# Two graph layers and a routed feed-forward: edge sums kept by blocks of 128 nodes instead of by groups of 20 chunks

### What does this kernel compute?

```python
def _rgcn_layer(x, W, self_w, b, src, dst, edge_type, num_nodes):
    xW = jnp.einsum('ni,rio->rno', x, W)
    msg = xW[edge_type, src]
    agg = jax.ops.segment_sum(msg, dst, num_segments=num_nodes)
    return agg + x @ self_w + b

def _L0_gnn_ref(x, ...):
    h = jax.nn.relu(_rgcn_layer(x, W1, self_w1, b1, src, dst, edge_type, N_NODES))
    return _rgcn_layer(h, W2, self_w2, b2, src, dst, edge_type, N_NODES)

def _L0_ffn_ref(h, ...):            # D = 256, F = 1024, E = 8 experts
    logits = x @ gate_w + gate_b
    probs = jax.nn.softmax(logits, axis=-1)
    idx = jnp.argmax(probs, axis=-1)
    prb = jnp.take_along_axis(probs, idx[:, None], axis=1)[:, 0]
    one_hot = jax.nn.one_hot(idx, E, dtype=jnp.float32)
    pos = (jnp.cumsum(one_hot, axis=0) * one_hot).sum(-1).astype(jnp.int32) - 1
    kept = pos < C                  # C = ceil(1.25 * T / E)
    buf = jnp.zeros((E, C, D)).at[idx, pos_safe].set(x, mode='drop')
    hmid = jax.nn.relu(jnp.einsum('ecd,edf->ecf', buf, w1) + b1[:, None, :])
    ybuf = jnp.einsum('ecf,efd->ecd', hmid, w2) + b2[:, None, :]
    y_tok = ybuf[idx, pos_g] * (prb * kept)[:, None]
    return jnp.nan_to_num(y_tok, nan=0.0, posinf=10000.0, neginf=-10000.0)

x = x + _L0_gnn_ref(_layernorm(x), ...)
x = x + _L0_ffn_ref(_layernorm(x)[None], ...)[0]
```

### What was edited?

The sums no longer belong to a group of chunks but to fixed blocks of 128 nodes. One buffer holds three blocks (384 nodes, used as a ring, with 14 columns past its end that are folded back onto its start). A block is complete 4 chunks after its nominal 16; then 16 products follow over the next 14 chunks, in which the block's sums are the stationary operand and 256 weight columns move, so that a product's result comes out as rows. The self product and the bias (a product with one row of ones) are put into the same PSUM bank ahead of them. The last two blocks close at chunks 306 and 313. Each block's rows are evicted at once: in layer 1 through a ReLU and a table write of that block alone, in layer 2 by an addition to x and a plain write to `out`. In layer 2 the blocks are normed, gated, ranked and given their slots in four batches (6, 6, 4 and 4 blocks), with the steps of the first three put between chunks; the last batch comes after the last chunk. GpSimd scatters 20 blocks as before, but no longer writes 20 blocks to `out`. The loops over groups on TensorE and VectorE are written out as 313 chunks. The gathers, the chunk sums, their additions and the experts keep their form. Inputs that do not fit the fixed blocks take a slower path of many passes, which this input does not take.

```diff
+HELD = 3
+SPAN = HELD * P
+WIDE = SPAN + WIN
+PER_BLOCK = P * E // N // P
+LATE, EARLY = 4, 10
+W_STEPS = R * H
+BATCHES = ((0, 6), (6, 12), (12, 16), (16, 20))
-W_STEPS = R * H * H
...
+def closes(b):
+    return CHUNKS if b == NK - 1 else (NK - 1) * PER_BLOCK + 2 if b == NK - 2 else (b + 1) * PER_BLOCK + LATE
...
+def w_steps_after(b, u):
+    first, slots = closes(b) + 2, STEPS_OF if b < NK - 2 else 8
+    done = lambda v: min(W_STEPS, max(0, -(-(v - first) * W_STEPS // slots)))
+    return range(done(u), done(u + 1))
...
 @block.sync
+            for b in range(NK):
+                sp.wait_ge(L[0]["evicted"], b + 1)
+                sp.dma_start(block_rows(table[1], b), f_rows[0:rows_of(b), b, :]).then_inc(L[1]["table_in"], 16)
...
+            for b in range(NK):
+                sp.wait_ge(L[1]["evicted"], b + 1)
+                sp.dma_start(block_rows(out, b), x_rows[0:rows_of(b), b, :]).then_inc(over_out, 16)
...
 @block.gpsimd
+                for c in range(CHUNKS):
+                    if c == 0:
+                        pool.wait_ge(src_ready, 1)
+                        pool.wait_ge(S["table_in"], (6 if l == 0 else NK) * 16)
...
+                    gather(l, c)
...
+            for j, (k0, k1) in enumerate(BATCHES):
+                pool.wait_ge(slots_ready, j + 1)
+                for k in range(k0, k1):
+                    pool.indirect_dma_start(disp, ..., rows[0:rows_of(k), k, :], ...).then_inc(disp_in, 16)
-            for k in range(NK):
-                pool.indirect_dma_start(out, ..., x_rows[0:held, k, :], ...).then_inc(over_out, 16)
...
 @block.scalar
+            def relu_rows(S, b, nth=0):
+                act.wait_ge(S["w_done"], nth * NK + b + 1)
+                nc.scalar.activation(f_rows[:, b, :], block_sum[b % 2], ACT.Relu).then_inc(S["evicted"], 1)
+            def clear(S, b):
+                act.wait_ge(S["w_done"], b + 1)
+                nc.scalar.activation(accum[:, :, :, held(b)]..., zeros[...], ACT.Copy).then_inc(S["zeroed"], 1)
...
 @block.tensor
+            def self_step(S, l, b, nth=0):
+                for h in range(H):
+                    nc.tensor.matmul(block_sum[b % 2], turned_rows[:, b % 2, h, :], weights[l][:, h, R, :],
+                                     start=(h == 0), stop=False)
+                nc.tensor.matmul(block_sum[b % 2], ones[0:1, 0:P], gnn_bias[:, l, :], start=False, stop=False)
+            def weight_step(S, l, b, w):
+                if w == 0:
+                    pe.wait_ge(S["added"], closes(b))
+                    if b and b % HELD == 0:
+                        pe.wait_ge(S["folded"], b // HELD)
+                r, h = w // H, w % H
+                ins = nc.tensor.matmul(block_sum[b % 2], accum[:, h, r, held(b)], weights[l][:, h, r, :],
+                                       start=False, stop=(w == W_STEPS - 1))
-                    ins = nc.tensor.matmul(bank[2 + ho][:, 0:GROUP_WIN], weights[l][:, h, r, ho * 128:(ho + 1) * 128],
-                                           accum[:, bass.ds(at, GROUP_WIN)], ...)
...
+                for c in range(CHUNKS):
+                    pe.wait_ge(S["slot"][c % RING], (c // RING + 1) * 16)
+                    pe.wait_ge(S["hot"], c + 1)
+                    if c >= SUMS:
+                        pe.wait_ge(S["added"], c + 1 - SUMS)
+                    sum_chunk(S, c, c % RING)
+                    for b in range(NK):
+                        if c == turn_after(b): ... turn(S, b)
+                        if c == self_after(b): ... self_step(S, l, b)
+                        for w in w_steps_after(b, c):
+                            weight_step(S, l, b, w)
...
+                for b in range(NK - 2, NK):
+                    for u in range(CHUNKS, CHUNKS + 2 * PER_BLOCK):
+                        for w in w_steps_after(b, u):
+                            weight_step(S, l, b, w)
+                if l == 1:
+                    route(LATE_BATCH)
-                res = cols[1 - l]
-                pe.wait_ge(S["complete"], 1)
-                for i in range(NK // 2):
-                    ... four transposes of res, last.then_inc(S["back"], 1)
...
 @block.vector
+                    add_chunk(c, accum[:, :, :, bass.ds(offs[c % OFFSETS], WIN)]).then_inc(S["added"], 1)
+                    if c + HOTS < CHUNKS:
+                        one_hot(S, c + HOTS, c)
+                    for b in range(HELD - 1, NK, HELD):
+                        if c == closes(b) - 1:
+                            fold(S)
+                    if l == 1:
+                        for b in range(NK - 2):
+                            if c == finish_after(b) + 2:
+                                add_block(S, b)
+                        for j in EARLY_BATCHES:
+                            for step in routing_steps(j):
+                                if c == routing_chunk(j, step):
+                                    route(j, step)
+                if l == 1:
+                    for b in range(NK - 2, NK):
+                        add_block(S, b)
+                    for step in routing_steps(LATE_BATCH):
+                        route(LATE_BATCH, step)
```

More of the change, by code:

```diff
@@ L64, with opens, turn_after, self_after @@
 NAN_INF_TO = 10000.0
-def w_steps_after(u, count):
-    first, slots = 1, count - 3
-    done = lambda v: min(W_STEPS, max(0, (v - first) * W_STEPS // slots))
-    return range(done(u), done(u + 1))
+assert CAP <= SLOTS and RING % CLAIM == 0 and HOTS < LAST_CHUNKS and NK == BATCHES[-1][1]
+assert (CHUNKS - 1) % EDGE_TILES == 0 and EDGE_ROWS < 128 and PER_BLOCK * P * N == P * E
+def closes(b):
+    return CHUNKS if b == NK - 1 else (NK - 1) * PER_BLOCK + 2 if b == NK - 2 else (b + 1) * PER_BLOCK + LATE
+def opens(b):
+    return (b - HELD) * PER_BLOCK + 2 * PER_BLOCK + EARLY
+def turn_after(b):
+    return min(b * PER_BLOCK + 8, CHUNKS - 5)
+def self_after(b):
+    return min(b * PER_BLOCK + 12, CHUNKS - 2)
+def w_steps_after(b, u):
+    first, slots = closes(b) + 2, STEPS_OF if b < NK - 2 else 8
+    done = lambda v: min(W_STEPS, max(0, -(-(v - first) * W_STEPS // slots)))
+    return range(done(u), done(u + 1))
+def finish_after(b):
+    return closes(b) + PER_BLOCK
+def batch_at(j):
+    return finish_after(BATCHES[j][1] - 1) + 2
+def gated_at(j):
+    return batch_at(j) + 9 + BATCHES[j][1] - BATCHES[j][0]
+EARLY_BATCHES = range(len(BATCHES) - 1)
+LATE_BATCH = len(BATCHES) - 1
+assert all(gated_at(j) + 14 < CHUNKS for j in EARLY_BATCHES)
+assert all(finish_after(b) < opens(b + HELD) for b in range(NK - HELD))
+def routing_chunk(j, step):
+    a, g, rows = batch_at(j), gated_at(j), BATCHES[j][1] - BATCHES[j][0]
+    before = (a + 1, a + 1, a + 2, a + 4, a + 4, a + 5)
+    after = (g, g + 1, g + 3, g + 4, g + 5, g + 6, g + 7, g + 8, g + 11, g + 12, g + 13, g + 14)
+    return (before + tuple(a + 6 + i for i in range(rows)) + after)[step]
+def routing_steps(j):
+    return range(18 + BATCHES[j][1] - BATCHES[j][0])
 def build(nc, io, out):
@@ L381, in _ @@
-            normalise(1)
+            at = PER_BLOCK - LATE
+            pool.tensor_copy(bound[:, 0, :], bound_i[:, 0, at:at + CHUNKS])
+            at = PER_BLOCK - EARLY
+            pool.tensor_copy(bound[:, 1, :], bound_i[:, 0, at:at + CHUNKS])
+            at = HELD * PER_BLOCK - LATE
+            pool.tensor_copy(bound[:, 2, :], bound_i[:, 1, at:at + CHUNKS])
+            pool.drain()
+            pool.memset(bound[:, 0, closes(NK - 2):], float(NK * P))
+            pool.drain().then_inc(consts, 1)
@@ new lines, in _, with gather @@
+            pool.wait_ge(norm_ready, 1)
+            for k in POOL_ROWS:
+                pool.tensor_scalar(f_rows[:, k, :], x_rows[:, k, :], mean[0][:, k:k + 1], inv_std[0][:, k:k + 1],
+                                   ALU.subtract, ALU.mult).then_inc(rows_ready_p, 1)
+            def gather(l, c):
+                pool.indirect_dma_start(
+                    ring[:, c % RING, :], None, table[l],
+                    bass.IndirectOffsetOnAxis(ap=src_rows[:, c:c + 1], axis=0),
+                ).then_inc(L[l]["slot"][c % RING], 16)
@@ new lines, in _ @@
+                passes = passes_of(pool)
+                with pool.If(passes > 1):
+                    with pool.Fori(1, passes) as k:
+                        for c in range(CHUNKS):
+                            if c % CLAIM == 0:
+                                taken = min(c + CLAIM, CHUNKS) - RING if c >= RING else 0
+                                pool.wait_ge(S["summed"], k * CHUNKS + taken)
+                                pool.sem_inc(S["claimed"], 1)
+                            gather(l, c)
+                    pool.wait_ge(again[l]["rows_out"], NK * 16)
+                    if l == 1:
+                        pool.wait_ge(slots_ready, 2 * len(BATCHES))
@@ L533, in split_w1, with route @@
+            def route(j, nth=0):
+                square_root(j, nth)
+                for k in range(*BATCHES[j]):
+                    take_normed(k, nth)
+                exponentials(j, nth)
```

(146 more changed lines are left out.)

906 lines of the change are left out of this document (398 added, 508 removed).

### What did one profiled run look like?

How to read it: one execution, slowest core, us unless ns; L and a number is a source line. 1 busy time by engine, 2 the same in 40 slices (tenths; PEclk the granted TensorE clock), 3 DMA queues, 4 the chain that set the end, 5 groups by cost and what they waited for, 6 DMA issues and landing times.

```text
span 1115.8 us, 20373 instructions
## 1 busy us (share of the span) xinstructions
PE 935.1 (84%) x5846; PEld 840.7 (75%) x5846; DVE 595.4 (53%) x1707; ACT 214.3 (19%) x262; POOL 685.2 (61%) x722
## 2 busy tenths in 40 slices
PE   3698889989888887999998899999999802999992
PEld 3478788878877877959877778778788802999992
DVE  6545555545544441346654454544552650799993
ACT  4120100000011000221001100000001101657560
POOL 2677777777777771377777777777774147423132
PEclk9798989999999999699999999999999755999996
DMA  8335544444444442633333333333332023464630
GB/s 267 101 107 163 150 145 120 119 118 121 120 120 131 122 118 60 215 104 104 105 106 104 104 107 104 103 106 106 103 105 66 2 82 110 140 201 123 210 90 18
DMA packets 69718, 131.12 MB, mean 118 GB/s; under 512 B 17287, under 2 KB 44336, under 8 KB 69675
## 3 DMA queue, kind: packets, MB, share of 16 engines
q0 software_dynamic: 34272, 88.00, 27.1%
q1 hardware_dynamic: 35040, 42.13, 12.3%
q10 hardware_dynamic: 363, 0.48, 0.2%
HBM read 113.09 MB, written 22.48 MB: 121 GB/s over the span
## 4 chain that ended last, share of the span: by engine, by line
PE 66%; POOL 11%; DMA 10%; issue 8%; DVE 2%; DVEq 1%; ACT 0%; SPq 0%; POOLq 0%; ACTq 0%
PE bank L698 23%; PE bank L680 22%; POOL ring L398 9%; DMA ring<-table,src_rows 8%; PE bank L777 4%; PE bank L778 4%; PE bank L779 4%; PE bank L663 3%; PE bank L637 3%; POOL dispatched L412 1%; PE bank L762 1%; DMA rows<-in_x 1%; DVE accum L997 1%; PE bank L801 1%; PE bank L786 1%
## 5 line engine op out<-in xcount | busy, mean ns | idle before, releaser
L398 POOL DMA_INDIRECT ring<-table,src_rows x626 | 593.5, 948 | 235.2 <-issue 173.3
L698 PE MATMUL bank<-hot,ring 128*128 128x112 f32 x2504 | 418.3, 295 | 75.1 <-DMA ring<-table,src_rows 40.6
L698 PEld LDWEIGHTS bank<-hot,ring 128*128 128x128 f32 x2504 | 352.3, 200 | 150.9 <-issue 81.5
L997 DVE TENSOR_TENSOR accum<-bank,accum 128x224 f32 x626 | 245.6, 392 | 369.2 <-PE bank L698 323.1
L680 PE MATMUL bank<-accum,weights 128*128 (+1 forms) x2048 | 408.3, 324 | 2.6 <-DVE accum L997 2.1
L680 PEld LDWEIGHTS bank<-accum,weights 128*128 128x128 f32 x2048 | 319.9, 197 | 3.7 <-DVE accum L997 2.5
L476 ACT ACTIVATE accum<-empty_rows 128x2816 f32 (+1 forms) x34 | 86.7, 2550 | 637.9 <-PE bank L680 637.8
L988 DVE TENSOR_SCALAR hot<-key_iota,key 128x112 f32<-128x112 f32 x626 | 181.1, 292 | 0.2
L428 POOL DMA_INDIRECT out<-y_out,slot_info x32 | 35.9, 1121 | 107.4 <-DVE y_out L1188 100.4
L1007 DVE TENSOR_TENSOR cols<-bank,cols 128x176 f32 x64 | 21.9, 342 | 51.9 <-issue 34.6
L777 PE MATMUL bank<-slot_hi,w_hi 128*128 128x392 f32 x128 | 44.6, 348 | 1.2 <-DVE slot_lo L1194 1.2
(11 more groups left out here) (169 smaller groups left out, 628.0 us busy)
## 6 DMA issues: line engine op xcount, KB each, us to landing
w_raw<-in_L_ffn_w SPq DMA_DIRECT2D x16, 1024.0 KB, 6.7
ring<-table,src_rows POOLq DMA_INDIRECT x626, 2.8
dispatched<-empty_rows SPq DMA_DIRECT2D x16, 393.5 KB
weights<-in_L_gnn_W SPq DMA_DIRECT2D x4, 1024.0 KB, 7.1
table<-rows SPq DMA_DIRECT2D x8, 512.0 KB
slot_rows<-dispatched SPq DMA_DIRECT2D x8, 392.0 KB
slot_res<-dispatched SPq DMA_DIRECT2D x8, 392.0 KB
rows<-in_x SPq DMA_DIRECT2D x3, 640.0 KB, 7.1
```

Of the source, the lines that this page charges most:

```text
L398: pool.indirect_dma_start(ring[:, c % RING, :], None, table[l], bass.IndirectOffsetOnAxis(ap=src_rows[:, c:c + 1], axis=0),).then_inc(S["s ...
L698: last = nc.tensor.matmul(chunk_sum[u % SUMS][:, h, :], ring[:, q, h * 128:(h + 1) * 128], hot[:, u % HOTS, :], start=True, stop=True)
L997: V.tensor_tensor(at, chunk_sum[u % SUMS].rearrange("c h (r n) -> c h r n", r=R), at, ALU.add)\
```

### What were the times without the change?

| | us |
|---|---|
| median of 3 timed runs | 1116.78 |
| the profiled execution | 1117.59 |
| its span | 1115.8 |
| PE busy | 935.1 (84%) |
| PEld (weight loads) busy | 840.7 (75%) |
| POOL busy | 685.2 (61%) |
| DVE busy | 595.4 (53%) |
| ACT busy | 214.3 (19%) |
| gathers, 626 on POOL | 593.5 busy |
| type weight products on PE (L680) | 408.3 busy |
| chunk sums on PE (L698) | 418.3 busy |
| granted TensorE clock, whole span | 0.918 |

### Faster or slower?

The edit saved 4.7% of the run time.

The changed kernel takes 1064.02 us (median of 4 runs, 1061.06 to 1066.86) against 1116.89 us before (four runs here; the three of the table ahead of the prediction have 1116.78), a ratio of 0.9527 with a 95% interval of 0.9499 to 0.9555. It is 53 us faster; 1053 us was forecast, with a range of 1042 to 1070 us. The profiled execution is the fastest of the four (1061.06 us, span 1059.3 us).

A forecast was written before the change was run, and what follows sets the result against it. The prediction took GpSimd's gathers to bind inside the layers, so only the two gaps gain: 1116.8 - 16 (between the layers) - 48 (behind layer 2) = 1053 us, range 1042 to 1070; faster 0.94, the same 0.01, slower 0.05.

The forecast's parts named there:

- The gathers bind inside the layers: Inside both layers: GpSimd's gathers set the pace, 1.25 us a chunk, unchanged, so savings on PE there bring nothing.
- TensorE stays below the gathers: Inside the layers: chunk sum, one 256-column product and spread small products make 1.1 us a chunk, under 1.25.
- way to end slower: Inside the layers: PE or VectorE needs over 1.35 us a chunk; at 1.40, 94 us lost, 1147 us; slower 0.05.
- The gap between the layers: Between the layers: GpSimd's idle 35.95 us becomes 20 us, 16 us saved.
- The gap behind layer 2: Last gather to first expert's product: 40 us in place of 87.9, 48 us saved, sixteen blocks' scatters fitting earlier.
- the 28 us: Behind layer 2: time to the last batch's slots, before three more scatter intervals (4 us) and 7.8 us.
- its terms for the other gap: Between the layers: landing and last sum about 4.5 us, 22 products of 0.43 us each 9.5 us.
- the lower clock and table loads: Named error sources: PE at the lower clock, and table loads or code fetches in the late chain; no separate size given.
- the 64 us forecast: Whole kernel: 16 us saved between the layers plus 48 us behind layer 2, from 1116.8 to 1053 us.

The follow-up runs named there:

- the second: The changed kernel run once more, unaltered, on the chip of the other follow-up runs: 1062.14 us (1058.70 to 1064.74), ratio 0.9509 against the kernel before.

### Why was the prediction right?

**The main cause.** The kernel is 53 us faster because GpSimd, whose gathers bind both layers at 1.25 us a chunk, stands idle or scatters in line for less time in two gaps. In the profiled executions, which differ by 56.5 us, it is 15.9 us less between the layers and 40.6 us less between the last gather and the first expert. Of the 40.6, the scatters of sixteen blocks carry about 20: with all twenty scatters held until the last batch had its slots, the kernel took 1082.45 us against 1062.14. The rest is routing hidden between chunks. With all 20 blocks routed and scattered as one batch behind the last chunk the kernel took 1106.48 us, against 1117.36 before the change, so all but about 11 us of the gain was gone. In that run the last gather and the first scatter lay 62.8 us apart, against 35.6 in the changed kernel and 53.8 before: hiding the routing of sixteen blocks saves 27.2 us, and the new form of routing gives 9.0 of them back.

**The gathers bind inside the layers: right.** The forecast held that GpSimd's gathers set the pace of both layers, though TensorE had more busy time, so that cheaper products bring nothing there. The windows of the two kernels over the two stretches from first to last gather, layer 1 and then layer 2 (window, length, each engine's busy us, granted clock, DMA share, GB/s), before:

```profile
32.60:424.20 391.60, 345.17 (x2211) 307.83 (x2210) 195.86 (x658) 44.92 (x25) 296.50 (x313) 0.93 0.43 125
460.10:852.20 392.10, 361.45 (x2272) 309.88 (x2273) 192.57 (x647) 45.23 (x26) 296.98 (x313) 0.96 0.38 108
```

and after:

```profile
31.70:424.00 392.30, 346.81 (x1980) 290.85 (x1980) 192.61 (x646) 46.88 (x56) 296.94 (x313) 0.93 0.47 139
443.80:837.60 393.80, 358.36 (x2108) 296.18 (x2109) 221.63 (x777) 55.58 (x65) 298.68 (x313) 0.95 0.39 111
```

313 gathers take 391.6 to 393.8 us in all four, though TensorE issues 231 and 164 matmul records fewer and VectorE has 29 us more to do in layer 2. These rows alone do not decide between GpSimd and TensorE, since TensorE's busy time in them hardly changes either (345 and 361 us before, 347 and 358 after). The test that decides was made on the kernel before: with 448 of its 1024 weight products left out it took 1105.27 us, 11.7 less than the full one, all of it in the gaps, where 137 us would have come if TensorE bound. TensorE's 84% is the busier figure, but GpSimd at 61% is the one without a pause: 0.95 us of work and 0.30 us of issue, over and over. The Trainium skill, in "Perfetto Trace Analysis", section "What "DMA-bound" means", calls a sequencer whose track is solid with DMA slices bound by descriptor generation and not by the movement of data. The trace agrees that it is not the movement, as the DMA engines are 38 to 47% busy in these windows; but the track here is not solid, its slices fill 0.95 of each 1.25 us, and it binds all the same.

**TensorE stays below the gathers: right.** The forecast gave TensorE 1.1 us of work a chunk in the changed kernel, under the 1.25 of a gather; it measured 1.11 us in layer 1 and 1.14 in layer 2 (346.81 and 358.36 us for 313 chunks). No gather in either profiled execution of the changed kernel had more than 0.32 us of idle time ahead of it, but for the first of each layer, and layer 2 is 1.7 us longer, not 47 as at 1.40 us a chunk. The forecast's way to end slower did not happen.

**The gap between the layers: right, by parts that missed both ways.** The forecast's sum was 20 us in place of 35.95, and 20.08 was measured. That it fits so well is luck. The last chunk's sum came 6.0 us after the last gather, not 4.5; 24 products took 10.5 us, where 22 at 9.5 had been counted (two more fall behind the last chunk); the ReLU and the table write took 3.6 us, where about 6 had been left for them. With the whole table written behind the last block instead, the kernel took 1068.29 us, 6.2 more than the changed one. So the early writes are worth about 7 us of the 15.9 here, and the missing turn of 20 blocks back to rows about 9.

**The gap behind layer 2: right mechanism, too small a size.** The forecast had 40 us from the last gather to the first expert in place of 87.9, with sixteen of the twenty scatters out of the way; it measured 47.3, with sixteen out of the way. The term that was mis-sized is the 28 us from the last gather to the last batch's slots; it measured 35.6. Its parts are 6.6 to the last sum, 10.4 of products, 4.0 to add, norm and begin normalising, 6.5 to turn and gate four blocks, 3.8 to the picks, 2.4 for the product of picks, 1.9 to the slots. The forecast did not split its 28 us. If its terms for the other gap (4.5 and 9.5 us) stand for the first two parts, then of the 7.6 us missed 2.1 are the last sum, 0.9 the two further products, and the other 4.6 lie in the routing.

The chain of waits (start us, us, what) shows what holds the last sum back, which is no longer the gathers:

```profile
838.32 2.28 DVEq L1205
...
840.95 0.39 DVE accum L1087
...
841.82 1.10 PE bank L751 x4
842.92 0.62 PE bank L753 x2
843.54 0.63 PE bank L733 x4
```

VectorE spends 2.28 us loading the next chunks' offsets into registers (L1205) before it adds a chunk and a block, and TensorE makes the last block's self and bias products (L751, L753) ahead of the last sum (L733). The forecast counted neither.

The longest step of the routing is turning and gating. One block at a time is turned, copied by ScalarE and gated, from one PSUM region: a round trip of 1.23 us a block. The windows of the changed kernel show at which clock:

```profile
845.00:855.00 10.00, 9.55 (x45) 8.06 (x43) 1.26 (x3) 0.00 (x0) 7.56 (x9) 1.00 0.46 172
855.00:859.00 4.00, 0.00 (x0) 0.00 (x0) 2.68 (x16) 0.20 (x1) 2.61 (x3) 0.85 0.34 115
859.00:873.00 14.00, 7.71 (x34) 7.11 (x34) 4.72 (x25) 3.04 (x6) 0.00 (x0) 0.50 0.02 4
```

Up to 855 TensorE is 96% busy at a granted clock of 1.00 (2.4 GHz). Then it is idle for 4.5 us while VectorE adds and norms, and the whole turning and gating runs at 0.50 (1.2 GHz), where two gate products take 0.86 us. The same steps of an earlier batch, between chunks in a window (606 to 625 us) at a granted clock of 1.00, show what the clock costs (timeline, turn and gate, early and late):

```profile
607.84 0.38 PE L774 MATMUL bank<-ident,rows 128*128 128x128 f32 x2
...
610.04 0.51 PE L782 MATMUL bank<-gate_w,turned_normed 128*128 128x8 f32 x4
...
860.27 0.66 PE L774 MATMUL bank<-ident,rows 128*128 128x128 f32 x2 [0.56 <-ACT turned_normed L580]
...
860.72 0.86 PE L782 MATMUL bank<-gate_w,turned_normed 128*128 128x8 f32 x4
```

Each of the four turns is 0.28 us longer, and the last block's pair of gate products 0.35 us. By these rows the lower clock costs about 1.5 of the 6.5 us (an estimate), a third of the 4.6 us missed in the routing. The rest lies in small steps that the forecast had not listed, and is not split further. The forecast had named the lower clock and table loads as risks but put nothing in the sum for them; the load of the exponential table (1.28 us) did not matter, as it ran while the last gate products did. The Trainium skill, in "TensorE: Matmul & The Clock Gate", section "What's actually happening", names the same two levels and an idle engine as what brings the lower; the trace agrees, with 0.50 behind the idle stretch.

**What was not in the sum.** Of the 64 us forecast, the span of the profiled execution shows 56.5. The median of the four runs is 3 us above that execution. The changed kernel spread over 1058.70 to 1066.86 us in eight executions. Both traces are of executions near the low end (1061.06 and 1059.96 us), so no cause is shown. The granted clock does not order the executions: it was 0.932 at 1061.06 us and 0.935 at 1066.86 in the first four, 0.929 at 1058.70 and 0.927 at 1064.74 in the second.

### What carries over to other kernels?

Find the engine without a pause, counting its issue time, before costing another's savings: with 448 of 1024 products fewer the kernel before gained only 11.7 us, at and behind each layer's end. In a kernel of streamed stages, look at what stands between the last item of one stage and the first of the next, and ask which of it needs all items; work per block that can leave early (a table write, a norm, a scatter) moves under the stream even if its form is dearer. Here the new routing takes 45.6 us from the last product to the first scatter when it is done for 20 blocks at once, against 38.0 us in the old form (906.00 less the 867.96 at which the products ended, with the turn back to rows in it), and it pays only because sixteen blocks are hidden. What remains exposed is a chain of small steps, and is best costed one step at a time, with TensorE's steps taken from rows at the lower clock where it has stood idle before them, as it had here for 4.5 us.

### What did the runs show of the hardware?

A product of 256 moving fp32 columns takes 0.44 us back to back (10.54 us for 24) at the full clock, one of 176 columns 0.31 (9.81 us for 32), so the swap of operands costs the same per column: 1.72 and 1.74 ns. Product time fell by 7% (408.3 to 380.5 us busy), in line with the columns that move in all, 9% fewer: 640 x 256 = 163,840 against 1024 x 176 = 180,224. A gather of 128 rows of 1 KB and a scatter of 128 rows of 2 KB both hold GpSimd for about the same time, 1.25 and 1.29 us, so between these two the doubled bytes cost 0.04 us. The gathers of layer 2 began 3.1 us after the issue of the last block's 68 KB write (440.66 to 443.80 us); with the whole table, 2.6 MB in six writes, they began 10.8 us after the first issue (439.74 to 450.55), and the DMA engines moved 290 to 370 GB/s at over 90% busy from 440.8 to 447.6 us.
